# Third layer's expansion at 64 moving columns in one bank, ScalarE alone copying it, and gather indices made by ScalarE

## The chip, the cores and the metric

The program runs on one core of one Trainium2 chip. The metric is the device time of one launch in microseconds (us); three launches of the kernel before gave 9702.02, 9712.89 and 9719.68 us, median 9712.89 us. The engines are named as in the profile: PE is TensorE (PEld its weight loads, PEq and PEldq its sequencer), DVE is VectorE, ACT is ScalarE, POOL is GpSimd, SP is SyncE, which issues most DMAs.

## The reference

Four graph layers in a row on 12,500 nodes of 128 features and 212,500 edges (100,000 in both directions and a loop on each node, sorted by destination). Each layer normalises the nodes, takes the relu, passes messages along the edges, sums them by node and adds the sums to the nodes:

```python
x = x + L0(h, edge_attr_20, edge_weight, src, dst, ...)
x = x + L1(h, [src, dst], edge_attr_32, ...)
x = x + h + segment_sum(h[src], dst)                       # layer 2
vals = coeff[None, :] * h[src][:, ki] * edge_attr_16[:, kj]   # layer 3, 64 paths
x = x + zeros.at[dst].add(zeros.at[:, ko].add(vals))
```

The layers count from 0 here and in the code. The title's "third layer" is the one numbered 3, the last. Of it only 64 columns of each edge's source row are needed, the ones that `ki` picks.

## The kernel before

Nodes lie in 98 windows of 128. Edges are laid out twice, by destination block and by source block, in chunks of K = 4 edges; 128 chunks are a group of 512 edges, and there are 568 groups (`m.groups`). Every edge stage is a pipeline over these groups, written by hand with `in_step`: each engine has its own loop with eight groups to a turn, each stage of an engine runs with a lead of so many groups, and semaphores tie the engines together. Between stages all engines meet at the end of a block.

The change touches three places.

`load_a` (from line 1594) reloads the node table from DRAM with one DMA of SP, while POOL clears the sums. DVE does nothing in it.

`expand_by_src` (from line 1748) runs for layers 2 and 3. For each group it writes to DRAM, for each of the 512 edges, the row of its source node. SP loads the places of four groups at once (L1827). DVE makes from them the one-hot matrix of a group, 128 by 512 in f32 (L1777, `spread_out`, four groups ahead). PE reads the group's window number into a register (L178), waits for three semaphores (L1797 to L1799) and does four matmuls (L1801): the one-hot is the stationary operand, 128 by 128, the window's rows of the node table are the moving one, 128 columns in both layers. Two matmuls go into each of two banks, and there are four such pairs of banks (`SLOTS`). DVE copies the first bank (L1785), ACT the second (L1816), in layer 3 only columns 0 to 63 of each. SP waits for both copies (`wait_apart`, L242) and stores the group (L1834), 128 KB in layer 3. In layer 3 the table is what `project` made with `pick_in`, whose columns 64 to 127 are zero.

`sums_by_dst` (from line 1844) follows in layers 2 and 3. POOL gathers the rows of a group by an indirect DMA (L1896), into a ring of eight slots. Its 128 indices are made by DVE (`make_index`, L1907, lead 8): `chunk_b` clamped to the last row and turned to int32. DVE also makes the one-hot (L1913), adds up (L1159) and in layer 3 multiplies (L1924, `weigh`); ACT widens the one-hot to f32 (L1951, `widen`). PE sums with four matmuls a group (L1981 in layer 2, L1975 in layer 3, where one more, L1964, precedes them).

An f32 matmul is recorded as two weight loads and two matmuls, so that 568 groups of four are 4544 records of each. `before_reuse(q, n)` is the count at which group q may write over what group q - n used, and `after(q)` the count at which group q is done.

Of the kernel before, what the change touches and what calls it, by code (L numbers as in the profile page):

```python
# [15 lines left out]
F32 = mybir.dt.float32  # L16
# [5 lines left out]
ALU = mybir.AluOpType  # L22
ACT = mybir.ActivationFunctionType
AX = mybir.AxisListType

P = 128
F = 128
# [211 lines left out]
def wait_apart(m, eng, sem, value):  # L239


    eng.wait_ge(sem, value).then_inc(m.waits_apart[eng.engine], 1)  # L242
# [1351 lines left out]
def load_a(nc, m):  # L1594

    with ExitStack() as ctx:
        loaded, cleared = (ctx.enter_context(nc.semaphore(n)) for n in ("e_loaded", "e_cleared"))
        block = ctx.enter_context(nc.Block())

        @block.sync  # L1600
        def _(sp):
            sp.dma_start(m.table[:, :, :], m.a_rows.rearrange("(w p) f -> p w f", p=P)).then_inc(loaded, 16)
            sp.wait_ge(loaded, 16)

        @block.gpsimd
        def _(pool):
            pool.memset(m.acc[:, :, :], 0.0).then_inc(cleared, 1)
            pool.wait_ge(cleared, 1)
# [139 lines left out]
def expand_by_src(nc, m, layer, table, to, columns):  # L1748

    W, N = m.windows, m.groups  # L1750
    with ExitStack() as ctx:
        def sb(name, shape, dt=F32):
            return ctx.enter_context(nc.sbuf_tensor(name, shape, dt))

        places = sb(f"f_places_{layer}", [P, DEEP, G * P], U8)
        oh_t = sb(f"f_onehot_t_{layer}", [P, SLOTS, G * P])
        out = sb(f"f_out_{layer}", [P, DEEP, G, columns])
        own_ps = [[ctx.enter_context(nc.psum_tensor(f"f_own_ps{b}{h}_{layer}", [P, BANK], F32))[:, 0:2 * F]
                   .rearrange("p (g f) -> p g f", g=2) for h in range(2)] for b in range(SLOTS)]
        stored = m.row_in  # L1760
        stored.use(DEEP, 1)
        placed = m.placed
        placed.use(DEEP, 1)
        spread = Steps(nc, ctx, f"f_spread_{layer}", before=7)
        owned = Steps(nc, ctx, f"f_owned_{layer}", before=3)
        taken = Steps(nc, ctx, f"f_taken_{layer}", before=3)
        taken_too = Steps(nc, ctx, f"f_taken_too_{layer}", before=3)
        block = ctx.enter_context(nc.Block())

        @block.vector  # L1770
        def _(v):
            def spread_out(q, k):
                quad = k - k % SLOTS

                v.wait_ge(placed.sems[quad], placed.after(q - k % SLOTS, quad))
                v.wait_ge(owned.sem, owned.before_reuse(q, SLOTS))
                v.tensor_scalar(oh_t[:, k % SLOTS, :], places[:, k, :], m.place1[:, 0:1], None, ALU.is_equal  # L1777
                                ).then_inc(spread.sem, 1)

            def take(q, k):  # L1780
                s = k % SLOTS

                v.wait_ge(stored.sems[k], stored.before(q, k))
                v.wait_ge(owned.sem, owned.after(q))
                v.tensor_copy(out[:, k, 0:2, :], own_ps[s][0][:, :, 0:columns]).then_inc(taken.sem, 1)  # L1785

            taken.start(v)
            spread.start(v)
            in_step(v, N, DEEP, (0, take), (4, spread_out))

        @block.tensor
        def _(pe):
            def own(q, k):
                s = k % SLOTS
                window = window_register(nc, pe, m.window_b, q, W)

                pe.wait_ge(taken.sem, taken.before_reuse(q, SLOTS))  # L1797
                pe.wait_ge(taken_too.sem, taken_too.before_reuse(q, SLOTS))
                pe.wait_ge(spread.sem, spread.after(q))  # L1799
                for j in range(G):  # L1800
                    last = pe.matmul(own_ps[s][j // 2][:, j % 2, :], oh_t[:, s, j * P:(j + 1) * P],  # L1801
                                     table[:, bass.ds(window, 1), 0:F].rearrange("p w f -> p (w f)"),
                                     start=True, stop=True)
                last.then_inc(owned.sem, 1)

            owned.start(pe)
            in_step(pe, N, DEEP, (1, own))

        @block.scalar
        def _(act):  # L1810
            def take(q, k):
                s = k % SLOTS

                act.wait_ge(stored.sems[k], stored.before(q, k))
                act.wait_ge(owned.sem, owned.after(q))
                act.activation(out[:, k, 2:4, :], own_ps[s][1][:, :, 0:columns], ACT.Copy).then_inc(taken_too.sem, 1)  # L1816

            taken_too.start(act)
            in_step(act, N, DEEP, (0, take))

        @block.sync
        def _(sp):
            def load_places(q, k):

                if k % SLOTS == 0:
                    wait_apart(m, sp, spread.sem, spread.before_reuse(q + SLOTS - 1, DEEP))
                    sp.dma_start(places[:, k:k + SLOTS, :].rearrange("p s e -> p (s e)"), places_of(m.sloc_rows, q, SLOTS)  # L1827
                                 ).then_inc(placed.sems[k], 16)

            def store(q, k):  # L1830

                wait_apart(m, sp, taken.sem, taken.after(q))
                wait_apart(m, sp, taken_too.sem, taken_too.after(q))
                sp.dma_start(group_of(to, q, G * columns), out[:, k, :, :].rearrange("p g f -> p (g f)")  # L1834
                             ).then_inc(stored.sems[k], 16)

            in_step(sp, N, DEEP, (DEEP, load_places), (0, store))
            for q in range(N - DEEP, N):
                sp.wait_ge(stored.sems[q % DEEP], stored.after(q, q % DEEP))
        stored.again(N)  # L1840
        placed.again(N, SLOTS)


def sums_by_dst(nc, m, layer, source, columns, weighted):

    W, N = m.windows, m.groups
    with ExitStack() as ctx:
# [53 lines left out]

        @block.vector
        def _(v):
            def make_index(q, k):

                v.wait_ge(came.sems[k], came.before(q, k))
                v.tensor_scalar(index[:, k, :], m.chunk_b[:, bass.ds(q, 1)], float(N * P - 1), None, ALU.min  # L1907
                                ).then_inc(indexed.sem, 1)

            def make_onehot(q, k):  # L1910

                v.wait_ge(widened.sem, widened.before_reuse(q, 2))
                v.tensor_tensor(  # L1913
                    oh_bf[:, k % 2, :, :],
                    m.dloc_a[:, bass.ds(q, 1), :].rearrange("p g k -> p (g k)").unsqueeze(1).to_broadcast([P, P, G]),
                    m.iota1_turned[:, :, :], ALU.is_equal).then_inc(onehot.sem, 1)

            def weigh(q, k):
                b = k % 2

                v.wait_ge(came.sems[k], came.after(q, k))
                v.wait_ge(summed.sem, summed.before_reuse(q, 2))
                v.wait_ge(pathed.sem, pathed.after(q))
                v.tensor_tensor(value[:, b, 0:G, :],  # L1924
                                path_ps[b][:, 0:G * columns].rearrange("p (g f) -> p g f", g=G),
                                other[:, k, :, :], ALU.mult).then_inc(valued.sem, 1)

            add = adding(nc, v, m, added, m.window_a, lambda k: sum_ps[k % SLOTS][:, 0:F], F,
                         columns if weighted else P)

            def add_summed(q, k):

                v.wait_ge(summed.sem, summed.after(q))
                add(q, k)

            added.start(v)
            if weighted:
                v.memset(sh_t[K * NS:P, :, :], 0.0)
                v.memset(value[:, :, G:, :], 0.0).then_inc(padded, 1)
                valued.start(v)  # L1940
                in_step(v, N, DEEP, (0, add_summed), (DEEP, make_index), (2, weigh), (3, make_onehot))
            else:
                in_step(v, N, DEEP, (0, add_summed), (DEEP, make_index), (3, make_onehot))

        @block.scalar
        def _(act):
            def widen(q, k):

                act.wait_ge(summed.sem, summed.before_reuse(q, 2))
                act.wait_ge(onehot.sem, onehot.after(q))  # L1950
                act.activation(oh[:, k % 2, :, :], oh_bf[:, k % 2, :, :].rearrange("p n g -> p g n"), ACT.Copy  # L1951
                               ).then_inc(widened.sem, 1)

            widened.start(act)
            in_step(act, N, DEEP, (2, widen))

        @block.tensor
        def _(pe):
# [154 lines left out]
```

## Time and profile before

| | us |
|---|---|
| median of three runs | 9712.89 (9702.02 to 9719.68) |
| the profiled execution | 9706.17 |
| its span (first to last instruction) | 9704.4 |
| mean granted TensorE clock in it | 0.977 |
| expansion of layer 2 | 598 |
| sums of layer 2 | 753 |
| expansion of layer 3 | 549 |
| sums of layer 3 | 801 |

The last four are stretches cut at the first and last instructions of each stage. The granted clock is a share of 2.4 GHz: 1.00 is 2.4 GHz, 0.50 is 1.2 GHz. Matmuls are pipelined and a record is longer than the distance to the next one, so the pace is to be read from how many records fit in a stretch, not from the mean duration.

### The profile page before, as it was taken

To read this page: it belongs to the slowest core of one execution; us is meant where nothing else is said; L and a number is where in the kernel's file an instruction comes from. 1 tells how busy PE (TensorE), PEld (TensorE's weight loads), DVE (VectorE), ACT (ScalarE), POOL (GpSimd) and SP (SyncE) were. 2 spreads that over 40 slices of the span, in tenths; PEclk is the share of its full clock that TensorE was granted. 3 is DMA by queue.
4 is the path that set the end of the run, shared out by engine and by line. 5 is a ranking of instruction groups with operands and counts; after the bars stand their busy time and mean duration, and the time that the engine had idled before them with its cause. 6 is when DMAs were issued, how large, how long until landed. Compare 5 with 4: busy or idle time off the path is not lost. (4 is left out here: it accounts for less than half of the span.)

```text
span 9704.4 us, 295345 instructions
## 1 busy us (share of the span) xinstructions
PE 8703.6 (90%) x73830; PEld 7834.6 (81%) x73831; DVE 7223.2 (74%) x20459; ACT 4621.7 (48%) x11021; POOL 3987.5 (41%) x3959
## 2 busy tenths in 40 slices
PE   5489999999968888799899989999799886999998
PEld 4279888888857777799688889998788775998997
DVE  9667777777768787799855569999676555777886
ACT  0067767777756566400522246665434554323454
POOL 0057777777734444300077720000002774004774
PEclk9999999999989999999999999998899999999998
DMA  9966666666669999988288866663788676565446
GB/s 399 427 224 234 230 229 230 232 233 233 229 196 348 344 348 345 309 276 275 64 281 280 278 206 183 183 184 100 252 312 272 209 209 127 175 203 153 121 121 97
DMA packets 1688133, 2268.66 MB, mean 234 GB/s; under 512 B 400426, under 2 KB 1157074, under 8 KB 1675282
## 3 DMA queue, kind: packets, MB, share of 16 engines
q1 hardware_dynamic: 1444626, 1592.16, 50.5%
q0 software_dynamic: 243456, 675.91, 21.5%
q8 instruction: 21, 0.34, 0.0%
q14 instruction: 30, 0.25, 0.0%
HBM read 1014.10 MB, written 1253.25 MB: 234 GB/s over the span
## 5 line engine op out<-in xcount | busy, mean ns | idle before, releaser
L834 POOL DMA_INDIRECT edges_by_dst<-x_nodes,o_index x1664 | 1710.7, 1028 | 560.3 <-issue 393.9
L1896 POOL DMA_INDIRECT node_table<-h_by_src,d_index x568 | 541.1, 953 | 1970.1 <-DVE d_index L1907 1788.3
L1951 ACT ACTIVATE d_onehot<-d_onehot_bf 128x512 f32<-128x512 bf16 x1136 | 766.0, 674 | 791.8 <-DVE d_onehot_bf L1913 567.3
L1582 POOL DMA_INDIRECT hidden_by_src<-segment_sums,c_index x568 | 589.5, 1038 | 973.1 <-DVE segment_sums L1530 792.2
L1896 POOL DMA_INDIRECT node_table<-g_by_src,d_index x568 | 542.4, 955 | 848.5 <-DVE d_index L1907 643.5
L1324 POOL DMA_INDIRECT messages_by_src<-segment_sums,a_index x568 | 563.0, 991 | 640.3 <-DVE segment_sums L1256 427.0
L1285 PE MATMUL a_own_ps<-node_table,segment_sums 128*128 x4544 | 652.2, 287 | 181.4 <-ACT segment_sums L1312 116.0
L1285 PEld LDWEIGHTS a_own_ps<-node_table,segment_sums 128*128 128x128 f32 x4544 | 552.3, 192 | 314.7 <-issue 311.4
L745 PE MATMUL o_look_ps<-node_table,o_onehot_t 98*128 98x196 f32 x3328 | 781.4, 360 | 15.6 <-DVE segment_sums L635 11.9
L1816 ACT ACTIVATE f_out<-f_own_ps 128x256 f32<-128x256 f32 (+1 forms) x1136 | 376.0, 331 | 782.3 <-PE f_own_ps L1801 782.3
L1981 PE MATMUL d_sum_ps<-node_table,d_onehot 128*128 128x128 f32 x4544 | 635.5, 286 | 121.1 <-DMA node_table<-h_by_src,d_index 104.0
L1981 PEld LDWEIGHTS d_sum_ps<-node_table,d_onehot 128*128 128x128 f32 x4544 | 550.4, 192 | 206.2 <-issue 107.8
L1159 DVE TENSOR_TENSOR segment_sums<-segment_sums,d_sum_ps 128x128 f32 (+1 forms) x1136 | 323.2, 284 | 450.2 <-PE d_sum_ps L1981 242.3
L1975 PEld LDWEIGHTS d_sum_ps<-d_onehot,d_value 128*128 128x128 f32 x4544 | 575.7, 191 | 94.2 <-DVE d_value L1924 53.1
L1709 PE MATMUL e_own_ps<-node_table,e_onehot_t 128*128 x4544 | 602.6, 276 | 38.4 <-DVE e_onehot_t L1678 38.3
L1801 PE MATMUL f_own_ps<-segment_sums,f_onehot_t 128*128 x4544 | 573.6, 282 | 70.6 <-DVE f_onehot_t L1777 52.4
L1975 PE MATMUL d_sum_ps<-d_onehot,d_value 128*128 128x128 f32 x4544 | 611.0, 277 | 17.2 <-DVE d_value L1924 16.6
L1801 PEld LDWEIGHTS f_own_ps<-segment_sums,f_onehot_t 128*128 128x128 f32 x4544 | 532.4, 192 | 111.8 <-issue 102.2
L1777 DVE TENSOR_SCALAR f_onehot_t<-f_places,place_from 128x512 f32<-128x512 uint8 x1136 | 543.5, 479 | 100.0 <-DMA f_places<-sloc_rows 94.3
L1554 PE MATMUL c_sum_ps<-node_table,segment_sums 128*128 x4544 | 585.7, 282 | 33.8 <-issue 28.7
L745 PEld LDWEIGHTS o_look_ps<-node_table,o_onehot_t 98*128 98x128 f32 x3328 | 503.9, 191 | 127.5 <-DVE segment_sums L635 37.5
L1720 PE MATMUL e_sum_ps<-e_hidden,e_onehot 128*128 128x129 f32 x4544 | 600.8, 274 | 0.3 <-issue 0.3
(228 smaller groups left out, 22164.7 us busy)
## 6 DMA issues: line engine op xcount, KB each, us to landing
a_rows_in<-edges_by_dst SPq DMA_DIRECT2D x568, 360.0 KB
edges_by_dst<-node_table SPq DMA_DIRECT2D x99, 2048.0 KB, 47.3
b_rows_in<-messages_by_src SPq DMA_DIRECT2D x568, 258.0 KB
messages_by_src<-node_table SPq DMA_DIRECT2D x416, 352.0 KB
e_hidden<-hidden_by_src SPq DMA_DIRECT2D x568, 256.0 KB
h_by_src<-f_out SPq DMA_DIRECT2D x568, 256.0 KB
hidden_by_src<-node_table SPq DMA_DIRECT2D x416, 349.5 KB
f_places<-sloc_rows SPq DMA_DIRECT2D x284, 256.0 KB, 3.6
```

Source lines behind the costliest of these rows:

```text
L745: pe.matmul(look_ps[:, at:at + 2 * W], oh_t[:, k % SLOTS, j * P:(j + 1) * P], m.before_unit[:, k % 2, j, :, :].rearrange("d c s -> d (c s) ...
L834: pool.indirect_dma_start(m.by_a, bass.IndirectOffsetOnAxis(ap=index[:, k, j:j + 1], axis=0), rows[:, k, j, 0:SENT], None).then_inc(sent.s ...
L1285: last = pe.matmul(own_ps[s][:, j * F:(j + 1) * F], oh_t[:, s, j * P:(j + 1) * P], m.table[:, bass.ds(window, 1), :].rearrange("p w f -> p ...
L1554: last = pe.matmul(sum_ps[s % 2][:, j, n, :], oh_t[:, s % 2, at:at + P], m.table[:, bass.ds(window, 1), :].rearrange("p w f -> p (w f)"), ...
L1582: pool.indirect_dma_start(m.by_b1, bass.IndirectOffsetOnAxis(ap=index[:, s, n:n + 1], axis=0), out[:, s, n, :, :].rearrange("p g f -> p (g ...
L1709: last = pe.matmul(own_ps[b][:, j * F:(j + 1) * F], oh_t[:, b, j * P:(j + 1) * P], m.table[:, bass.ds(window, 1), :].rearrange("p w f -> p ...
L1720: last = pe.matmul(sum_ps[k % SLOTS][:, 0:F + 1], oh[:, k % 2, j, :], hid[:, k, j, :], start=j == 0, stop=j == G - 1)
L1801: last = pe.matmul(own_ps[s][j // 2][:, j % 2, :], oh_t[:, s, j * P:(j + 1) * P], table[:, bass.ds(window, 1), 0:F].rearrange("p w f -> p ...
L1896: pool.indirect_dma_start(other[:, k, :, :].rearrange("p g c -> p (g c)"), None, source, bass.IndirectOffsetOnAxis(ap=index[:, k, :], axis ...
L1951: act.activation(oh[:, k % 2, :, :], oh_bf[:, k % 2, :, :].rearrange("p n g -> p g n"), ACT.Copy).then_inc(widened.sem, 1)
L1975: last = pe.matmul(sum_ps[k % SLOTS][:, 0:P], value[:, b, j:j + F // columns, :].rearrange("p g f -> p (g f)"), oh[:, b, j, :], start=j == ...
L1981: last = pe.matmul(sum_ps[k % SLOTS][:, 0:columns], oh[:, b, j, :], other[:, k, j, :], start=j == 0, stop=j == G - 1)
```

## The change

`load_a` gets one DVE instruction that clamps all of `chunk_b` at once. `sums_by_dst` loses `make_index` on DVE and gets it on ACT, as a plain copy to int32 behind `widen`, lead 8 as before. In `expand_by_src` everything stays as it is for layer 2 (`shared` is true there); for layer 3 the moving operand has 64 columns, all four matmuls of a group write one bank, DVE copies nothing and counts nothing, ACT copies all four parts in one instruction, and PE and SP each have one wait less per group.

```diff
@@ load_a
+        @block.vector
+        def _(v):
+            v.tensor_scalar(m.chunk_b[:, :], m.chunk_b[:, :], float(m.groups * P - 1), None, ALU.min)
@@ expand_by_src
-        own_ps = [[...[:, 0:2 * F].rearrange("p (g f) -> p g f", g=2) for h in range(2)] for b in range(SLOTS)]
+        shared = columns == F
+        parts = 2 if shared else 1
+        each = G // parts
+        own_ps = [[...[:, 0:each * columns].rearrange("p (g f) -> p g f", g=each) for h in range(parts)] ...]
...
-                v.tensor_copy(out[:, k, 0:2, :], own_ps[s][0][:, :, 0:columns]).then_inc(taken.sem, 1)
+                v.tensor_copy(out[:, k, 0:2, :], own_ps[s][0]).then_inc(taken.sem, 1)
-            taken.start(v)
             spread.start(v)
-            in_step(v, N, DEEP, (0, take), (4, spread_out))
+            if shared:
+                taken.start(v)
+                in_step(v, N, DEEP, (0, take), (4, spread_out))
+            else:
+                in_step(v, N, DEEP, (4, spread_out))
...
-                pe.wait_ge(taken.sem, taken.before_reuse(q, SLOTS))
+                if shared:
+                    pe.wait_ge(taken.sem, taken.before_reuse(q, SLOTS))
                 pe.wait_ge(taken_too.sem, taken_too.before_reuse(q, SLOTS))
                 pe.wait_ge(spread.sem, spread.after(q))
                 for j in range(G):
-                    last = pe.matmul(own_ps[s][j // 2][:, j % 2, :], oh_t[:, s, j * P:(j + 1) * P],
-                                     table[:, bass.ds(window, 1), 0:F].rearrange("p w f -> p (w f)"),
+                    last = pe.matmul(own_ps[s][j // each][:, j % each, :], oh_t[:, s, j * P:(j + 1) * P],
+                                     table[:, bass.ds(window, 1), 0:columns].rearrange("p w f -> p (w f)"),
...
-                act.activation(out[:, k, 2:4, :], own_ps[s][1][:, :, 0:columns], ACT.Copy).then_inc(taken_too.sem, 1)
+                act.activation(out[:, k, G - each:G, :], own_ps[s][-1], ACT.Copy).then_inc(taken_too.sem, 1)
...
-                wait_apart(m, sp, taken.sem, taken.after(q))
+                if shared:
+                    wait_apart(m, sp, taken.sem, taken.after(q))
                 wait_apart(m, sp, taken_too.sem, taken_too.after(q))
@@ sums_by_dst, vector
-            def make_index(q, k):
-                v.wait_ge(came.sems[k], came.before(q, k))
-                v.tensor_scalar(index[:, k, :], m.chunk_b[:, bass.ds(q, 1)], float(N * P - 1), None, ALU.min
-                                ).then_inc(indexed.sem, 1)
-                in_step(v, N, DEEP, (0, add_summed), (DEEP, make_index), (2, weigh), (3, make_onehot))
+                in_step(v, N, DEEP, (0, add_summed), (2, weigh), (3, make_onehot))
@@ sums_by_dst, scalar
+            def make_index(q, k):
+                act.wait_ge(came.sems[k], came.before(q, k))
+                act.activation(index[:, k, :], m.chunk_b[:, bass.ds(q, 1)], ACT.Copy).then_inc(indexed.sem, 1)
             widened.start(act)
-            in_step(act, N, DEEP, (2, widen))
+            in_step(act, N, DEEP, (2, widen), (DEEP, make_index))
```

## Rows read from the trace of the kernel before

**Rows 1.** The page: busy time of each engine over the span.
```profile
PE 8703.6 (90%) x73830; PEld 7834.6 (81%) x73831; DVE 7223.2 (74%) x20459; ACT 4621.7 (48%) x11021; POOL 3987.5 (41%) x3959
```

**Rows 2.** Windows, the four stages: stretch, length, PE, PEld, DVE, ACT, POOL, clock, DMA.
```profile
6836.00:7434.00 598.00, 573.56 (x4544) 532.44 (x4544) 467.69 (x1136) 218.30 (x568) 0.00 (x0) 0.99 0.88 310
7437.00:8190.00 753.00, 635.46 (x4544) 550.40 (x4544) 420.49 (x1701) 381.55 (x568) 541.08 (x568) 0.99 0.74 198
8282.00:8831.00 549.00, 537.60 (x4544) 520.42 (x4544) 392.00 (x1134) 157.42 (x567) 0.00 (x0) 1.00 0.63 202
8836.00:9637.00 801.00, 781.17 (x5680) 703.36 (x5680) 624.80 (x2265) 384.46 (x568) 542.40 (x568) 1.00 0.51 116
```

**Rows 3.** Lines by form, expansion of layer 3, 8300 to 8800 us.
```profile
L1801 PE MATMUL f_own_ps<-node_table,f_onehot_t 128*128 x4148 | 489.8, 278 | 10.6 <-issue 5.7 <-DVE f_out L1785 1.4 <-ACT f_out L1816 0.3
L1801 PEld LDWEIGHTS f_own_ps<-node_table,f_onehot_t 128*128 128x128 f32 x4147 | 473.4, 192 | 26.9 <-issue 23.7
L1777 DVE TENSOR_SCALAR f_onehot_t<-f_places,place_from 128x512 f32<-128x512 uint8 x519 | 248.2, 478 | 2.0 <-DMA f_places<-sloc_rows 0.6
L1785 DVE COPY f_out<-f_own_ps 128x128 f32<-128x128 f32 x519 | 151.4, 292 | 140.0 <-PE f_own_ps L1801 139.6
L1816 ACT ACTIVATE f_out<-f_own_ps 128x128 f32<-128x128 f32 x519 | 144.1, 278 | 356.7 <-PE f_own_ps L1801 356.7
```

**Rows 4.** Timeline of PE and SP, about one turn (start, length, count).
```profile
8507.53 7.09 PE L1801 MATMUL f_own_ps<-node_table,f_onehot_t 128*128 x62
8508.54 2.59 SPq L1834 DMA_DIRECT2D g_by_src<-f_out  x4
8511.44 0.35 SPq L1827 DMA_DIRECT2D f_places<-sloc_rows  x1
```

**Rows 5.** One line in PE's sequencer: count, durations, first and last start.
```profile
L1798 PEldq EVENT_SEMAPHORE  x8: 51/51/51, 8506.9 to 8513.1; - x8
L1798 PEldq EVENT_SEMAPHORE  x9: 51/51/51, 8506.9 to 8514.5; - x9
```

**Rows 6.** SP's own waits, 8300 to 8800 us.
```profile
SPq L242 <- DVE f_out L1785: 23.1, 100, 0.3
```

**Rows 7.** Timeline of PE, look-up at 1500.4 us, an earlier stage.
```profile
1500.22 0.33 PE L745 MATMUL o_look_ps<-node_table,o_onehot_t 98*128 98x196 f32 x1
1500.38 0.21 PE L747 MATMUL o_look_ps<-o_onehot,segment_sums 128*128 128x98 bf16 x1
1500.38 0.30 PEld L745 LDWEIGHTS o_look_ps<-node_table,o_onehot_t 98*128 98x128 f32 x2
1500.43 0.40 PE L745 MATMUL o_look_ps<-node_table,o_onehot_t 98*128 98x196 f32 x1
```

**Rows 8.** Windows, granted clock: start of the stage, three others.
```profile
8282.00:8286.00 4.00, 3.85 (x18) 3.86 (x19) 1.79 (x6) 0.32 (x2) 0.00 (x0) 0.50 0.27 87
6700.00:6785.00 85.00, 81.19 (x259) 53.95 (x259) 80.96 (x346) 26.18 (x85) 0.00 (x0) 0.50 0.00 0
9641.70:9680.00 38.30, 38.09 (x179) 37.80 (x178) 25.81 (x90) 26.64 (x87) 0.00 (x0) 0.50 0.00 0
8060.00:8130.00 70.00, 47.45 (x334) 40.20 (x333) 30.45 (x124) 27.64 (x42) 40.10 (x43) 1.00 0.92 156
```

**Rows 9.** Timeline of PE, last stage, and the group of its weight loads.
```profile
9641.29 38.51 PE L1086 MATMUL u_out<-pick_out,u_sums 64*128 64x128 f32 x180 [0.16 <-DVE x_nodes L1134]
...
L1086 PEld LDWEIGHTS u_out<-pick_out,u_sums 64*128 64x128 f32 x196 | 40.3, 316 | 2.6 <-issue 2.6
```

**Rows 10.** The index on DVE, and a steady stretch of sums, layer 3.
```profile
L1907 DVE TENSOR_SCALAR d_index<-chunk_b 128x1 int32 x560 | 79.6, 142 | 0.0
...
8900.00:9000.00 100.00, 100.00 (x742) 91.66 (x741) 81.61 (x297) 50.03 (x74) 68.75 (x73) 1.00 0.42 119
```

**Rows 11.** Windows, sums of layer 2: the indices (DVE), the gathers (POOL).
```profile
7434.00:7800.00 366.00, 43.01 (x291) 0.99 0.69 206
7434.00:7800.00 366.00, 274.72 (x288) 0.99 0.69 206
```

More of the change, by code:

```diff
@@ L1757, in expand_by_src @@
         out = sb(f"f_out_{layer}", [P, DEEP, G, columns])
-        own_ps = [[ctx.enter_context(nc.psum_tensor(f"f_own_ps{b}{h}_{layer}", [P, BANK], F32))[:, 0:2 * F]
-                   .rearrange("p (g f) -> p g f", g=2) for h in range(2)] for b in range(SLOTS)]
+        shared = columns == F
+        parts = 2 if shared else 1
+        each = G // parts
+        own_ps = [[ctx.enter_context(nc.psum_tensor(f"f_own_ps{b}{h}_{layer}", [P, BANK], F32))[:, 0:each * columns]
+                   .rearrange("p (g f) -> p g f", g=each) for h in range(parts)] for b in range(SLOTS)]
         stored = m.row_in
@@ L1940, in _ @@
                 valued.start(v)
-                in_step(v, N, DEEP, (0, add_summed), (DEEP, make_index), (2, weigh), (3, make_onehot))
+                in_step(v, N, DEEP, (0, add_summed), (2, weigh), (3, make_onehot))
             else:
-                in_step(v, N, DEEP, (0, add_summed), (DEEP, make_index), (3, make_onehot))
+                in_step(v, N, DEEP, (0, add_summed), (3, make_onehot))
         @block.scalar
```

## The prediction

> **What bounds the kernel now.** I read the page first: PE is busy in 90% of the span and no other engine comes near [rows 1]. Then I cut the span into stages [rows 2]. The change touches four of them by its text: both sums (753 and 801 us) and, in layer 3 alone, the expansion (549 us); `load_a` gets one instruction. In the expansion of layer 3 the lines view shows a PE that hardly idles, and DVE and ACT waiting for it [rows 3].
>
> Its pace: 62 records take 7.09 us [rows 4]; less one record's own 0.28 us that is 6.81 us over 61 steps, 0.112 us each, 0.893 for the eight records of a group. 568 groups would take 507 us; the stage takes 549, 0.967 a group. The 42 us between are at the sequencer and not in the array. One wait line of PE's sequencer recurs after 6.2 us for seven groups, 0.886 each, and the step over the end of a turn takes 1.4 us (14.5 less 13.1) [rows 5]. So PE's instructions are issued hardly faster than the array uses them up, nothing is saved up for the end of a turn, and the array runs dry there. SP is as full: four stores and a load follow each other in 2.90 us and some 0.75 more, 0.91 a group, and SP waits in only 23.1 of 500 us [rows 4, 6].
>
> **The moving operand, 128 to 64 columns.** Half the columns need half the streaming: 0.053 in place of 0.107 us of the 0.112. What else is in a record is the load of the one-hot, 128 by 128 in f32, 4147 of them, recorded at 192 ns and overlapping [rows 3]. How often such a load can be made, the look-up stage shows [rows 7]: behind the short bf16 matmul of L747 PE begins the f32 matmul of L745 0.05 us later, and that record lasts 0.40 us where its like, with its weights there in time, lasts 0.33. It stood for 0.07 us until the weights were in. Both loads of L745 take 0.30 us together and one takes 0.19, so they begin 0.11 apart. An f32 load of 128 columns thus fills 0.11 us, the very pace of now. At the full clock the 64 columns therefore save nothing on PE: bounds 0 (loads bind) to half of 507 us (they don't), and I take 0, since the row is of the same size of load.
>
> **The clock.** The stage begins at a granted share of 0.50, which is 1.2 GHz (the first of [rows 8]): 18 records in 4 us, packed without a gap with 128 columns each, and then it is 1.00 to the end. With 64 columns the array streams in only half of each record's time, from the first group on. Two stretches stayed at 0.50 though PE was recorded busy. Update of layer 1: 81 of 85 us busy, but 259 records only, 0.33 us apart. The last stage: 180 records in 38.5 us with no gap, but each uses 64 of 128 rows [rows 8, 9]. Against these stands a stretch that stayed at 1.00 with 334 records in 70 us, 0.21 apart, the streaming thinned to about half (the last of [rows 8]); but it entered at 1.00, and the changed stage enters at 0.50. Half the array's work at 1.2 GHz is what the last stage did, and it was never raised in 38 us. I expect the same here.
>
> The price at 1.2 GHz: 179 records in 38.3 us, 0.214 each [rows 8]; weight loads there average 316 ns against 192 [rows 9, 3]. The load then fills about twice 0.11, and so binds at 0.214 too, 1.71 us a group. Bounds: 0.112 (if the load did not slow down) to 0.22. I take 0.213, since the loads of rows 9 did lengthen: 4544 x 0.213 = 968 us, and 3 for the ends, 971 in place of 549: +422. The sequencer (0.886), SP (0.91) and DVE all lie inside 1.71 us, so that what they save is worth nothing.
>
> **One bank, ACT alone.** DVE loses 568 copies of 292 ns. ACT's instruction covers 256 columns in place of 128: between 278 ns and twice that, 556, against a group of at least 0.893 us in which it now waits 0.69 (356.7 over 519) [rows 3]. Nothing queues behind it; PE waits for that copy four groups on. If the cover were gone it would cost 0.28 us a group, 158 us. DVE keeps 478 ns a group. PE loses one of three waits: the event alone is 51 ns [rows 5], with the gap beside it up to 0.1, so that 0.886 becomes 0.79 to 0.84 and a turn's reserve of seven times 0.05 to 0.10 covers much of the 0.5 us by which 1.4 exceeds 0.89. SP loses one of two waits, 0 to 0.1 us a group. At the full clock the stage would then go from 549 down to PE's 507 and 2 to 15 for the slow start and left-over gaps: 509 to 522, taken 517, or -32. At the low clock: 0.
>
> **The index on ACT.** DVE's instruction is 142 ns [rows 10]; ACT's is unknown here, between that and the 278 ns of a 128x128 copy [rows 3], taken 0.2. It now stands behind `widen`, so comes later: ACT is busy in 382 of 753 and 384 of 801 us [rows 2], and 568 x 0.2 = 114 us more leaves it a third idle. In layer 2 by 7800 us 291 indices and 288 gathers have begun [rows 11]: the index leads by three groups, POOL's gathers (275 of 366 us busy, the rest in short gaps) set the rate, and half a microsecond is lost from a lead of about 3.8. Cost 0; if the lead were gone, 0.5 us over a ring of eight, 0.06 a group, 36 us a stage. In layer 3 PE is busy in all of 100 us with 742 records [rows 10], ten to a group, 1.348 us a group. Four f32 calls (0.893) and the path matmul (two records of 256 columns, each twice the streaming of 0.107 and the rest of 0.005, 0.219) make 1.33. What DVE's relief can give back is 0 to 0.018 x 568 = 10 us; taken 4. In layer 2 it gives 0. The clamp once in `load_a` is a 128x568 instruction, by the 478 ns for 512 columns about 0.5 us, beside a table reload; taken 0.
>
> **Sum.** +422 - 4 = +418 on the profiled execution's 9706.2 (its span is 9704.4): 10124. That execution lies 7 us below the median of three, so as a median 10130.
>
> **Rivals.** *The clock rises as before.* For it: the stretch that held 1.00 at half the streaming, and that weight loads fill the time between, should they count. Against: the last stage, whose loads were as dense. Then -32 - 4: 9670, faster. The Trainium skill ("TensorE: Matmul & The Clock Gate", "What's actually happening") has an idle array at 1.2 and a busy one at 2.4 GHz. By that rule a stage of back-to-back instructions would be raised, and this rival holds.
>
> *Weights don't bind, PE halves.* For it: only that the L745 record might have been late for another reason. The stage would fall to SP's 0.80 to 0.91 us a group, 455 to 517; taken 480: 9633. The same page ("Back-to-back issue gap") gives the distance as columns over 2.4 GHz and 2.5 ns, isolated. By that formula, two passes of 64 would be some 58 ns a record. The standing record of rows 7 speaks against it.
>
> *Low clock, but loads keep their 0.11 us.* Then 64 columns at 1.2 GHz (0.107) fit as well, and the stage stays at 509 to 549: 9670 to 9706. Against: 316 ns in rows 9.
>
> *The index comes too late.* ACT's `widen` waits for PE's sums, the index behind it, the gather behind that. It would decide once the gather's landing is what PE waits for and the lead is under 0.5 us. +36 in one or both sums on top of -32 elsewhere: 9710 to 9745.
>
> **Chances.** Forecast 0.58; clock rises 0.28; PE halves 0.05; low clock with unslowed loads 0.05; late index with a full clock 0.04. The forecast's own range is 10080 to 10165 (0.205 to 0.22 a record). As it and the first rival hold 0.86, the range for 8 in 10 reaches from 9655 to 10165. A difference under 0.2% (19 us) can't be told from none. Faster: the first two rivals and half of the third, 0.35. Same: 0.05. Slower: 0.60.
>
> **What would show it.** In the changed profile: the granted clock of the expansion of layer 3 (0.50 throughout, or 1.00 after some us); records per us there (4.7, or 8.9, or above 10); its length (970, 517 or 480); the event L1798's like recurring closer than 0.886 if the sequencer was relieved; ACT's copy between 278 and 556 ns; sums of layer 2 at 753 and of layer 3 at 791 to 801; in layer 2 indices still ahead of gathers. I am wrong if the clock in that stage goes to 1.00 and stays.

## The result, and the profile after

The changed kernel takes 10120.73 us (median of four, 10117.39 to 10128.08) against 9716.28 for the kernel before (four runs by then): a ratio of 1.042, 95% interval 1.0408 to 1.0432. It is slower by 4.2%, some 404 us. The profiled execution has a span of 10121.7 us, 417 more than before.

The windows of the changed kernel, the four stages and a middle piece of the third (stretch, length, PE, PEld, DVE, ACT, POOL, granted clock, DMA):

```profile
6843.00:7442.00 599.00, 573.40 (x4544) 531.93 (x4544) 467.20 (x1134) 217.90 (x567) 0.00 (x0) 1.00 0.88 309
7446.00:8197.00 751.00, 635.58 (x4544) 549.72 (x4544) 356.42 (x1134) 432.81 (x1132) 539.16 (x568) 0.99 0.73 198
8289.00:9259.00 970.00, 969.64 (x4544) 969.46 (x4544) 275.74 (x568) 217.75 (x568) 0.00 (x0) 0.50 0.35 115
9262.00:10053.00 791.00, 768.80 (x5679) 718.28 (x5680) 561.85 (x1705) 436.82 (x1135) 572.35 (x568) 0.99 0.53 118
8400.00:9200.00 800.00, 800.00 (x3752) 800.00 (x3752) 228.27 (x469) 180.10 (x469) 0.00 (x0) 0.50 0.36 115
```

Set beside [rows 2], the third line holds the whole loss: 970 us for 549, +421. The clock column says 0.50 for all of it, and PE has no idle time at all: 3752 records in 800 us, one each 0.213 us. The other stages moved little: the expansion of layer 2, which the change leaves alone, is 599 against 598, the sums of layer 2 are 751 against 753 and those of layer 3 are 791 against 801. The remaining 7 us lie ahead of these stages: the expansion of layer 2 starts at 6843 us in place of 6836.

The lines view by form of the same middle piece, to be read against [rows 3]:

```profile
L1812 PE MATMUL f_own_ps<-node_table,f_onehot_t 128*128 x3752 | 800.6, 421 | 0.0
L1812 PEld LDWEIGHTS f_own_ps<-node_table,f_onehot_t 128*128 128x128 f32 x3752 | 800.5, 333 | 0.0
L1784 DVE TENSOR_SCALAR f_onehot_t<-f_places,place_from 128x512 f32<-128x512 uint8 x469 | 228.3, 487 | 572.2 <-PE f_own_ps L1812 572.2
L1827 ACT ACTIVATE f_out<-f_own_ps 128x256 f32<-128x256 f32 x469 | 180.1, 384 | 620.3 <-PE f_own_ps L1812 620.3
```

The same weight load that was recorded at 192 ns is now recorded at 333. DVE and ACT wait for PE in two thirds of the time and more. ACT's one copy is 384 ns.

The index on ACT, by form from 9300 to 9950 us, and then two windows from 7444 to 7810 us, the indices and the gathers, which answer to [rows 10, 11]:

```profile
L1963 ACT ACTIVATE d_index<-chunk_b 128x1 int32 x482 | 90.7, 188 | 0.0
...
7444.00:7810.00 366.00, 55.04 (x294) 0.99 0.71 207
7444.00:7810.00 366.00, 275.33 (x290) 0.99 0.71 207
```

It costs 188 ns a piece, and the indices are still ahead of the gathers, 294 to 290.

### The profile page after: what moved, and what is told of

It reads as the page before. It is cut to its first block and busy times, and to the rows that moved or that the text cites. A ratio compares the mean times of both kernels' runs of the same rounds, so it can differ in the third digit from the quotient of the medians.

```text
span 10121.7 us, 292871 instructions
## 1 busy us (share of the span) xinstructions
PE 9131.3 (90%) x73830; PEld 8302.8 (82%) x73831; DVE 7001.6 (69%) x18756; ACT 4787.7 (47%) x12157; POOL 4017.0 (40%) x3959
## 5 line engine op out<-in xcount | busy, mean ns | idle before, releaser
L1908 POOL DMA_INDIRECT node_table<-g_by_src,d_index x568 | 572.3, 1008 | 1227.4 <-ACT d_index L1963 1057.8
L1827 ACT ACTIVATE f_out<-f_own_ps 128x256 f32<-128x256 f32 x1136 | 436.4, 384 | 1145.0 <-PE f_own_ps L1812 1145.0
L1812 PE MATMUL f_own_ps<-node_table,f_onehot_t 128*128 x4544 | 969.6, 421 | 5.0 <-DVE f_onehot_t L1784 5.0
L1812 PEld LDWEIGHTS f_own_ps<-node_table,f_onehot_t 128*128 128x128 f32 x4544 | 969.5, 333 | 5.2 <-issue 5.2
```

Of the source, the lines that this page charges most:

```text
L1812: last = pe.matmul(own_ps[s][j // each][:, j % each, :], oh_t[:, s, j * P:(j + 1) * P], table[:, bass.ds(window, 1), 0:columns].rearrange( ...
L1908: pool.indirect_dma_start(other[:, k, :, :].rearrange("p g c -> p (g c)"), None, source, bass.IndirectOffsetOnAxis(ap=index[:, k, :], axis ...
```

## The experiments

Two theories were open. Mine: the third layer's expansion enters at 1.2 GHz, 64 moving columns never get it out of there, and the weight loads set the pace at either clock. The rivals: the loss comes from the single bank, from ACT copying alone, or from the index; or 64 columns can't hold the full clock even when they have it; or the weights don't bind. Stage lengths below run from the first to the end of the last of the expansion's matmuls in layer 3, before 549.1 us, changed kernel 969.6. Sums are from the first gather to the end of the last matmul. The experiments ran on three chips, and the same code differs a little between them: with the index on ACT the sums of layer 3 took 791 to 792 us in all profiled runs of two chips and 795 to 796 in those of the third. Differences of some us are therefore taken between runs of one chip.

**The change taken apart.** The index alone (the expansion of before):

```diff
-        (expand_by_src of the changed kernel)
+        (expand_by_src of the kernel before)
```

> Only the index moves to ACT and the clamp goes to the reload of the table; the expansion is that of before. Forecast's theory: sums of layer 3 shorter by 4 to 10 us, sums of layer 2 unchanged, the whole 0 to 10 us faster than before. Rival (the index comes too late on ACT): one or both sums longer by up to 36 us, so 9740 or more.

Measured 9695.33 us, ratio 0.9972 (0.996 to 0.9985); stage 542.5; sums of layer 2 751.0, of layer 3 791.2. The index is not late: that rival falls. The expansion is that of the kernel before and yet 7 us shorter than in the profile of before; 542.5 is the length to set the other runs of this chip against. The gain of the timed runs, 15 to 39 us by the interval, is more than I had allowed.

The expansion alone (index and clamp as before):

> Only the expansion changes, the index stays on DVE. Clock theory: expansion of layer 3 at a granted 0.50 from end to end and 970 us long, the whole 10125 to 10135. Rival (the late index or its load on ACT takes part in the loss): clearly less than +410 us.

Measured 10134.58 us, ratio 1.042 (1.0404 to 1.0436); stage 969.6, clock 0.50; sums of layer 3 795.4. The loss is the expansion's, all of it. Against the run with the index alone, on the same chip, the sums of layer 3 differ by 4.2 us: this is what the index on ACT gives there (the two next runs, also of this chip and with the index on ACT, have 790.7 and 791.5).

**The columns alone.** All of the change, but 128 columns are moved into the one bank (cut to the operands):

```diff
+        moving = F if shared else F
-        [:, 0:each * columns]
+        [:, 0:each * F]
-        pe.matmul(own_ps[s][j // each][:, j % each, :], ..., table[:, bass.ds(window, 1), 0:columns] ...)
+        pe.matmul(own_ps[s][j // each][:, j % each, 0:moving], ..., table[:, bass.ds(window, 1), 0:moving] ...)
-        act.activation(out[:, k, G - each:G, :], own_ps[s][-1], ACT.Copy)
+        act.activation(out[:, k, G - each:G, :], own_ps[s][-1][:, :, 0:columns], ACT.Copy)
```

> The whole change, but the moving operand keeps 128 columns (four times 128 fill the one bank, ACT copies 64 of each). Clock theory: the stage rises to 1.00 after some 5 us, and with one wait less on PE and SP it takes 509 to 522 us in place of 549; the whole 9665 to 9685. Rival (the loss is in the single bank or in ACT copying alone): still near 10100. Rival (the stage isn't held by the sequencer): 549 as before, the whole near 9700.

Measured 9660.27 us, ratio 0.9935 (0.9921 to 0.9948): 0.65% faster than the kernel before. Its stage takes 509.4 us. Windows, the start, the rest, and 100 us of it:

```profile
8287.00:8291.00 4.00, 4.00 (x23) 4.00 (x24) 1.61 (x4) 0.77 (x2) 0.00 (x0) 0.58 0.30 102
8291.00:8796.00 505.00, 505.00 (x4524) 504.92 (x4522) 259.85 (x563) 216.45 (x565) 0.00 (x0) 1.00 0.72 219
8400.00:8500.00 100.00, 100.00 (x898) 100.00 (x897) 52.06 (x112) 42.91 (x112) 0.00 (x0) 1.00 0.71 219
```

The bank, ACT's single copy and the missing waits are all still in it; only the columns went back, and 460 us went with them. The clock is at 1.00 from the fifth microsecond on, and PE is busy in every microsecond, with 898 records in 100 us, 0.111 each. What is left of the change is a gain in this stage: 33 us against the run with the index alone (542.5), which has the expansion of before and ran on the same chip, 40 against the profile of before. The medians of the two runs agree with the 33: 9695.33 and 9660.27 us, 35 apart.

**How the stage is entered.** As the last one, but only the first groups move 128 columns and all others 64:

```diff
+            def own(q, k, moving=moving):
...
+                for q in range(2 * DEEP):
+                    own(q, q % DEEP, F)
+                with pe.Fori(0, N // DEEP - 2) as turn:
+                    for k in range(DEEP):
+                        own(turn * DEEP + (2 * DEEP + k), k)
```

The first loop is 16 groups with 128 columns, the second the other 552 with 64.

> As e3, but only the first 16 groups move 128 columns, the other 552 move 64. If the clock is decided by how the stage is entered: it rises to 1.00 in the first groups and holds, pace 0.112 us a record (loads bind), stage some 515 us, the whole near 9670. If 64 columns can't hold it: it falls back to 0.50 soon after the 16th group and the stage takes some 950 us, the whole 10100. If weights don't bind at the full clock: records 0.06 to 0.1 apart while it is at 1.00.

Measured 9667.95 us, ratio 0.9939 (0.9924 to 0.9954); stage 509.9. Windows of it: the start of the wide groups, their end with the first narrow ones, and two pieces at 64 columns:

```profile
8310.00:8316.00 6.00, 5.57 (x32) 5.58 (x33) 2.82 (x7) 1.15 (x3) 0.00 (x0) 0.62 0.24 81
8316.00:8330.00 14.00, 14.00 (x129) 14.00 (x127) 7.42 (x16) 6.17 (x16) 0.00 (x0) 1.00 0.60 192
8330.00:8820.00 490.00, 489.91 (x4388) 489.78 (x4387) 251.91 (x546) 210.51 (x548) 0.00 (x0) 1.00 0.72 220
8400.00:8500.00 100.00, 100.00 (x898) 100.00 (x897) 52.15 (x112) 42.99 (x112) 0.00 (x0) 1.00 0.71 220
```

This run says two things. 64 columns keep the full clock, for 490 us, once they have it. And at the full clock they save nothing: 898 records in 100 us, the count that 128 columns gave. So the pace isn't that of the streamed columns. That it is the weight load's rests on the record of [rows 7] and on PEld being busy in all of the 100 us; no run here changed the load.

The same with one wide group, `F if q < 1 else columns`:

> As the run with 16 wide groups, but only the first group moves 128 columns. If the clock must rise while the wide groups run: too short, 0.50 throughout, stage 970, whole 10090. Rival (any packed start will do, and 64 columns only need a start): 1.00 and 510 us.

One execution: 10138.61 us, stage 969.6, 0.50 throughout. One wide group isn't enough. In the run with 16 the clock rose in the fourth of them, after some 25 records; nothing between 1 and 16 was run.

**Other widths.** 96 columns from the first group:

> As e3 with 96 moving columns from the first group on: more streaming in each record than with 64, less than with 128. If the amount of streaming at entry decides: either it rises like 128 columns (stage 509 to 515, whole 9660 to 9680) or it stays at 0.50 (records 0.213 apart, stage 970, whole 10090); I lean to the first at 0.6. Rival (anything short of packed 128 columns stays low): 0.50 from end to end.

One execution: 9653.78 us, stage 510.4. 32 columns, a kernel that leaves out half of the columns that layer 3 needs:

> 32 moving columns, the other 32 that layer 3 needs are stored as zeros, so its sums lack them. At 0.50. If the weight load alone sets the pace at 1.2 GHz: 0.213 a record and 970 us as with 64, whole 10080 to 10090. Rival (load and streaming follow each other, 0.107 and 0.107 with 64 columns): 0.16 a record, stage 727 us, whole 9840.

One execution: 10115.67 us, stage 969.6. A window of 100 us each, first of the run with 96 columns:

```profile
8400.00:8500.00 100.00, 100.00 (x898) 100.00 (x897) 51.66 (x112) 43.01 (x112) 0.00 (x0) 1.00 0.71 220
```

and of the run with 32:

```profile
8400.00:8500.00 100.00, 100.00 (x471) 100.00 (x470) 28.68 (x59) 16.40 (x59) 0.00 (x0) 0.50 0.37 117
```

At 0.50, 32 columns go at 471 records in 100 us, the very pace of 64 (3752 in 800). Load and streaming therefore don't follow each other, and what takes the 0.213 us isn't the streaming. And 96 columns get out of 0.50, so that not every width short of 128 fails.

**Rows left idle.** My forecast leaned on the last stage, [rows 9], where only 64 of the 128 rows are used. If that is why it stays low, filling them must raise it. As the run with one bank and 128 columns, and:

```diff
-    m.pick_out = sb("pick_out", [NPATH, F])
+    m.pick_out = sb("pick_out", [P, F])
...
+            pool.memset(m.pick_out[:, :], 0.0)
...
-    rows_of = NPATH if layer == 3 else P
+    rows_of = P
```

> As e3, and the last stage's matmul uses all 128 rows (64 of them zeros) in place of 64. If rows left idle kept it at 0.50: the clock rises some us into that stage, its records come 0.11 to 0.2 apart with gaps (ACT and DVE at 0.3 us a window are next), the stage is 5 to 15 us shorter, whole 9645 to 9655. Rival (rows don't matter): 0.50 and 0.214 as before, whole 9660.

Measured 9662.79 us, ratio 0.9938 (0.9925 to 0.9952), no different from the run it builds on. But in the last stage the clock is another. Windows of this run, its first 5 us and then 30 us:

```profile
9594.00:9599.00 5.00, 4.08 (x21) 4.08 (x22) 2.19 (x8) 3.45 (x13) 0.00 (x0) 0.66 0.00 2
9600.00:9630.00 30.00, 26.53 (x171) 22.75 (x169) 21.92 (x86) 22.09 (x84) 0.00 (x0) 1.00 0.00 0
```

and the same 30 us of the run that it builds on, with 64 rows:

```profile
9600.00:9630.00 30.00, 30.00 (x142) 30.00 (x142) 19.43 (x71) 21.82 (x71) 0.00 (x0) 0.50 0.00 0
```

With 64 rows PE is busy throughout at 0.50; with 128 rows, the added ones all zeros, it stands at 1.00 and even idles in between. Both runs enter the stage at 1.00, after a pause of PE of 1.80 us, and both fall to 0.50 within some 2 us of its first matmul: only the one with 128 rows comes back, after some 3 us at 0.50. So the idle rows are not what took the clock away there, but what kept it from returning. The 196 records take 35.0 us in place of 41.5. The timed runs can't resolve these 6 us.

**Who held the stage before.** The run with one bank and 128 columns is 33 to 40 us faster in the stage than the expansion of before. It lacks one wait on PE, one on SP, and DVE's copy. Each wait was put back by itself, on a semaphore that is always high enough. With neither wait the stage is as long on all three chips: 509.4, 510.4 (the 96 columns) and 510.0 (the run with 128 rows in the last stage).

A third wait on PE, with a value of its own:

```diff
+                pe.wait_ge(spread.sem, spread.before_reuse(q, SLOTS))
```

> As e3, with a third wait back in PE's sequencer that is always met. If PE's sequencer held the stage before: the line recurs after 0.86 again, the stage goes from 509 back towards 535 to 549, whole 9690 to 9700. Rival (SP's or DVE's relief was what helped): 509 to 515, whole 9660 to 9665.

Measured 9670.73 us, ratio 0.9944 (0.9928 to 0.9961); stage 519.4. A second wait on SP, with a value of its own:

```diff
+                    wait_apart(m, sp, spread.sem, spread.after(q))
```

> As e3, with a second wait back on SP's queue that is always met. Sequencer theory: 509 to 515 us, whole 9660 to 9665, as SP is at 0.9 a group and the stores have a ring of eight. Rival (SP was a second bound): SP back at 0.91 to 0.92 a group and the stage at 517 to 525, whole 9668 to 9676.

Measured 9689.68 us, ratio 0.9977 (0.9968 to 0.9987); stage 537.6. This looked as if SP, not PE, had held the stage. But neither was the wait that had been taken out. Before, the two waits shared one value, so that the second was an event with no arithmetic of its own. Here, from 8330 to 8750 us, SP has 1001 events and 556 arithmetic instructions for its waits, where the run with neither wait has 587 and 411: one event a group more, and arithmetic in some of the groups. PE's line of the new wait is this:

```profile
L1812 PEldq ALU_OP  x232: 32/32/32, 8331.4 to 8749.9; - x116
L1812 PEldq EVENT_SEMAPHORE  x229: 51/51/51, 8330.0 to 8745.9; - x115
```

In half of the groups it is one more arithmetic instruction of 32 ns, in the other half an event of 51 ns that stands in place of one (the line of the wait before it has only 232 of 461). On average that is some 25 ns a group more, not 51. So both waits were put back in the form of before. On SP:

```diff
+                    wait_apart(m, sp, spread.sem, taken_too.after(q))
```

> As e3, but SP gets its second wait back in just the form of before (one more event, no more arithmetic), where the run with one more wait on SP also had to work out a value. If SP's queue was the tighter bound of before, since the places it loads are what DVE and so PE wait for: the stage at 525 to 535 us, DVE waiting for the places. If that run was slow by its extra arithmetic alone: 510 to 518.

Measured 9694.08 us, ratio 0.9967 (0.9954 to 0.998); stage 523.8. On PE:

```diff
+                pe.wait_ge(spread.sem, taken_too.before_reuse(q, SLOTS))
```

> As e3, but PE's sequencer gets its third wait back in just the form of before (an event of 51 ns). Sequencer theory of the forecast: recurs after 0.86 again, stage 535 to 549. After what one more wait on PE did (519): 515 to 525, and SP carries the rest.

Measured 9714.88 us, ratio 0.999 (0.998 to 0.9999); stage 550.6: all of it is back, with DVE's copy still gone. The waits from 8330 to 8750 us (us in total, times, longest), first with neither wait:

```profile
DVE f_onehot_t L1785 <- PE f_own_ps L1813: 104.5, 201, 1.4
DVE f_onehot_t L1785 <- DMA f_places<-sloc_rows: 95.7, 86, 1.6
```

then with the wait on PE:

```profile
DVE f_onehot_t L1785 <- PE f_own_ps L1815: 130.6, 306, 1.0
DVE f_onehot_t L1785 <- DMA f_places<-sloc_rows: 77.6, 87, 1.3
PEld f_own_ps L1815 <- issue: 20.2, 66, 0.5
PE f_own_ps L1815 <- issue: 4.7, 20, 0.4
```

then with the wait on SP:

```profile
DVE f_onehot_t L1785 <- DMA f_places<-sloc_rows: 200.1, 106, 2.4
DVE f_onehot_t L1785 <- PE f_own_ps L1813: 21.0, 25, 2.2
PEld f_own_ps L1813 <- issue: 6.3, 24, 0.4
```

With the wait on PE the loads of weights stand for "issue", as before the change in [rows 3]; with the wait on SP it is DVE that stands for its places, which SP hands out late, and PE hardly idles. PE's event was the bound, as forecast, and SP's is a second one some 27 us below it. On one chip the stage is 510.0 with neither, 523.8 with SP's and 550.6 with PE's; with both, and DVE's copy, it is 549.1 in the profile of before and 542.5 on the chip of the run with the index alone, so the two don't add up.

## Why the prediction was right, and where it was not

**The moving operand.** Forecast: at the full clock 64 columns save nothing, because an f32 load of 128 columns fills 0.11 us. Shown by the run with 16 wide groups: 0.111 us a record at 64 columns and 1.00. The rival in which PE halves is out. That it is the load which fills this time is still argued from [rows 7].

**The clock.** Forecast: 0.50 from end to end, because the stage enters there and streams in half of each record's time. That is what the changed kernel shows, and the 128-column run shows that the columns cause it. The likeness I drew to the last stage holds in part: when its idle rows were filled, the clock there rose again, but with and without them it had been at 1.00 when the stage began. The stretch I had put on the other side, the last of [rows 8], was no contradiction but the other half of the matter: holding 1.00 and getting to it are two things, and 64 columns can do the first alone. The Trainium skill ("TensorE: Matmul & The Clock Gate", "What's actually happening") has the clock rise when the engine is busy. The rule does not hold here as it stands: PE was recorded busy for 970 us without a gap and stayed at 0.50.

**The price.** 4544 x 0.213 and 3 us were 971; the stage took 969.6. The same page ("LDWEIGHTS (loading the stationary operand)") gives a load as columns over 1.2, an estimate of 107 ns for 128 columns. At 1.00 the trace agrees nearly (0.111 to 0.112 us from load to load), at 0.50 it doesn't: 0.213. The rival built on unslowed loads falls with this.

**One bank, ACT alone, one wait less.** ACT's copy, 278 to 556 ns forecast, is 384. That nothing of the relief counts at 1.2 GHz is right. What it would be worth at the full clock I had at -32 us (549 to 517). Measured without the clock's loss it is -33 on one chip (542.5 to 509.4), and the stage is 8 us shorter than the 517. What was too large in this length are the left-over gaps: I took 10 of 2 to 15 us, and 4544 records at the pace of the long window (505 us for 4524) are 507 us, which leaves 2. That the difference comes out all the same is partly luck, since 549 isn't the length of the old expansion on that chip. SP's event, which I had at 0 to 0.1 us a group, is worth 0.024 (523.8 less 510.0 over 568 groups), and PE's, with the gap beside it up to 0.1, is worth 0.071.

**The index.** 0.2 us forecast, 188 ns measured; lead kept; sums of layer 2 two us shorter where I had 0. Layer 3's sums are 9.7 us shorter than in the profile of before, but on one chip 4.2 us shorter than with the index on DVE (795.4 and 791.2), and 4 was the figure I took. The rest has the size of the difference between chips. Yet the timed runs with the index alone were 15 to 39 us faster. The profiled execution of that run is 13 us shorter than the one of before, of which its sums of layer 3 account for 9 and the expansion of layer 3, whose code was not touched, for 7. This gap between some 4 us of cause and 28 of median is open: no run here separated the clamp in the table's reload from the rest, or told a change of instruction positions from an effect of the index. Single profiles can't close it: from the update of layer 0 to that of layer 1 the runs with 128 columns and with 16 wide groups have the same code, reload included, and ran on the same chip, yet take 2040 and 2051 us.

**The sum.** 10130 forecast, 10120.73 measured. The expansion was off by 1 us (+421 for +422); the sums of layers 2 and 3 fell by 12 where I took 4, and the stages ahead, put at nothing, were 7 longer, which nothing here explains: two misses that cancel for the most part. The cases that I weighed against it were of the right kind. The first rival failed by one condition, the clock at entry: with that met by 16 wide groups the clock stayed at 1.00. That its 9670 is nearly the 9667.95 measured there is partly luck, as the kernel before had a median of 9723.14 on that chip.

## What to carry to other kernels

Before cutting the work of a matmul, ask what sets its pace and what the granted clock is when its stage begins: where the weight load sets the pace, fewer moving columns save nothing, and here they took away what gets the clock up, for +421 us in a 549 us stage. Columns and rows of zeros that look like waste may be what brings a stage to 2.4 GHz, and 16 wide groups at its start were enough to keep it there with narrow ones. Where PE runs packed, count what its sequencer issues per group: one event of 51 ns was worth 41 us over 568 groups (550.6 and 510.0). And compare runs of one chip: the same code differed by some us between chips.

## What the runs showed of the hardware that I had not expected

A stage at 64 columns held 1.00 for 490 us after 16 groups of 128, and never reached it after one such group. The distance between f32 records was the same for 32 and 64 columns at 0.50 (0.213 us), and for 64, 96 and 128 columns at 1.00 (0.111 us). In the last stage, 64 zero rows brought the clock back to 1.00 within some 3 us, where 64 rows left idle stayed at 0.50 to the end. One more wait that is always met is not free, and its price depends on what it adds to the sequencer. On SP, one more event in every group cost 14 us where another wait had already worked out the value (523.8 against 510.0), and 27 with arithmetic in some of the groups besides (537.6 against 510.4). On PE, an event of 51 ns in every group cost 41 us, and some 25 ns a group on average cost 9 (519.4 against 510.4).
